# Set-up operations on VectorE merged and reordered, one GpSimd operation split in four, in an attention-and-FFN layer

### Which function is being tuned?

```python
# x: (4, 1024, 512) float32; 16 heads of 32, 4 memory banks; FFN hidden size 2048
mod = (silu(c) @ wmod).reshape(4, 6, 1, 512)
sa, ca, ga, sb, cb, gb = mod[:, 0], ..., mod[:, 5]
ga = (2 * (ga >= 0) - 1) * maximum(abs(ga), 0.25)      # gb likewise
h = layernorm(x) * (1 + ca) + sa
sigma_q = elu(h @ Wq.T, per head) + 1
a = einsum('bhsd,nhde->bnhse', sigma_q, memories) / clip(sigma_q . memory_norms, 1e-6, None)
a = a * (memory_norms.sum(axis=(1, 2)) >= 1e-6)        # per bank: active or not
combined = einsum('nbhse,hn->bhse', a, softmax(bank_weights, axis=-1))
x = x + ga * (combined @ Wo.T)
h = layernorm(x) * (1 + cb) + sb
x = x + gb * (sparsify_2to4(silu(h @ w_gate) * (h @ w_up)) @ w_down)
```

### Which lines change?

VectorE: the gate table is made in two operations instead of eight, the gated memory table in four operations (one per group of 32 rows, all four blocks `k` at once) instead of sixteen. The layer-norm statistics of the second tile leave their place after the first subtile's scaling: two of four go between sigma's second and third group, the other two, with their aggregation and variance, between the signs of the gates and the operation that makes `gates`. GpSimd: the low half of the output weights is made in four operations of 512 columns instead of one of 2048, with one signal after the last.

```diff
@@ GpSimd
-            nc.gpsimd.tensor_tensor(wo_lo[:], h2_full[:], wo_hi[:].bitcast(F32), ALU.subtract).then_inc(wa_lo, 1)
+            for g in range(K):
+                ins = nc.gpsimd.tensor_tensor(wo_lo[:, g], h2_full[:, g], wo_hi[:, g].bitcast(F32), ALU.subtract)
+            ins.then_inc(wa_lo, 1)
@@ VectorE
-            for pair in range(PAIR * K):
-                ins = nc.vector.tensor_tensor(gate_cols[:, pair],
-                                              bank_sb[:, PAIR * pair:PAIR * (pair + 1)].rearrange("p h n -> p n h"),
-                                              active_sum[:].unsqueeze(2).broadcast_to([P, NB, PAIR]), ALU.mult)
+            by_head = gate_cols.rearrange("p b n h -> p b h n")
+            for h in range(PAIR):
+                ins = nc.vector.tensor_tensor(by_head[:, :, h], bank_sb[:, h::PAIR],
+                                              active_sum[:].unsqueeze(1).broadcast_to([P, PAIR * K, NB]), ALU.mult)
             link(ins)
             sigma_of(0, 0)
-            for k in range(K):
-                for hh in range(HG):
-                    rows = slice(DH * hh, DH * hh + DH)
-                    pair, h = hh // PAIR, hh % PAIR
-                    ins = nc.vector.tensor_tensor(mem_bd[rows, k, :, h, :], mem_raw[rows, k],
-                                                  gated(rows, PAIR * k + pair, h), ALU.mult)
+            for hh in range(HG):
+                rows = slice(DH * hh, DH * hh + DH)
+                pair, h = hh // PAIR, hh % PAIR
+                gated = gate_cols[rows, pair::PAIR, :, h].unsqueeze(3).broadcast_to([DH, K, NB, DH])
+                ins = nc.vector.tensor_tensor(mem_bd[rows, :, :, h, :], mem_raw[rows], gated, ALU.mult)
             ins.then_inc(mem_bd_ready, 1)
             sigma_of(0, 1)
+            dve.wait_ge(x_in[place(1)], 16)
+            for s in (0, 1):
+                ln_stats(1, 0, s, bn1_done)
             sigma_of(0, 2)
             dve.wait_ge(mem_hi_ready, 1)
             nc.vector.tensor_tensor(mem_lo[:], xn2[:, :, 0:NB * HALF], mem_hi[:].bitcast(F32),
...
                 nc.vector.tensor_scalar(gate_sign[:, i], bank[4 + i][:, 0:P], 0.0, 0.5, ALU.is_ge,
                                         ALU.subtract).then_inc(gate_sign_done, 1)
+            for s in (2, 3):
+                ln_stats(1, 0, s, bn1_done)
+            dve.wait_ge(bn1_done, 8)
+            ln_aggregate(1, 0, ag1_done)
+            ln_variance(0)
             dve.wait_ge(gate_sign_done, 2)
             dve.wait_ge(gate_abs_done, 2)
...
                 if first:
                     invert_norms(u, 0, first)
                     scale_banks(u, 0, first)
-                    x_wait()
-                    stats(0, 1, 2, 3)
-                    dve.wait_ge(bn1_done, 8)
-                    ln_aggregate(t + 1, 0, ag1_done)
-                    ln_variance(0)
```

More of the change, by code:

```diff
@@ L870, in _ @@
                 "p (b n h) -> p b n h", n=NB, h=PAIR)
-            def gated(rows, blk, h):
-                return gate_cols[rows, blk, :, h].unsqueeze(2).broadcast_to([DH, NB, DH])
             for hh in range(HG):
```

### What does the profiler show before the change?

One profiled execution on the slowest core, in us unless ns is written; L12 is line 12 of the kernel. 1 busy time (PEld: TensorE's weight loads), 2 busy tenths in 40 slices (PEclk: granted clock), 3 DMA queues, 4 the chain that ended last, 5 costly groups with the idle time before them and its releaser, 6 DMA issues.

```text
span 1415.6 us, 18994 instructions
## 1 busy us (share of the span) xinstructions
PE 1381.5 (98%) x6998; PEld 1147.0 (81%) x6998; DVE 877.4 (62%) x1275; ACT 507.5 (36%) x797; POOL 560.7 (40%) x395
## 2 busy tenths in 40 slices
PE   7999999998999999999999999999999999999998
PEld 5788888887788888888888888788888888888887
DVE  6787777778594645455555656574545555564637
ACT  5466676665633222222122234342222212222211
POOL 1755665666073313132331346471313133132312
PEclk9799999999999999999999999999999999999999
DMA  6303112213420202011010302230201101020102
GB/s 247 121 30 119 72 77 89 89 59 120 178 97 1 97 0 96 30 67 63 33 67 30 126 30 97 90 126 1 97 29 67 64 33 67 30 96 0 67 0 97
DMA packets 24127, 102.44 MB, mean 72 GB/s; under 512 B 2688, under 2 KB 3232, under 8 KB 14496
## 3 DMA queue, kind: packets, MB, share of 16 engines
q1 hardware_dynamic: 24096, 102.05, 19.4%
HBM read 68.47 MB, written 33.57 MB: 72 GB/s over the span
## 4 chain that ended last, share of the span: by engine, by line
PE 83%; DVE 10%; ACT 3%; issue 2%; DMA 1%; POOL 0%; SPq 0%; ACTq 0%; DVEq 0%
PE bank L1150 26%; PE bank L1152 25%; PE bank L1151 25%; PE bank L1224 2%; PE bank L1174 2%; DVE banks_r L968 1%; PE bank L1205 1%; DVE h_abs L1095 1%; DVE ln_raw L798 1%; PE bank L1234 1%; DVE pair_lo L1077 1%; ACT h_full L528 1%; DMA x_ring<-in_x_dram 1%; DVE both_of L1080 1%; DVE x_ring L931 0%
## 5 line engine op out<-in xcount | busy, mean ns | idle before, releaser
L1054 DVE TENSOR_TENSOR h_act<-bank,silu_g 128x512 f32<-128x512 f32 x128 | 88.0, 690 | 403.4 <-PE bank L1152 382.2
L462 POOL TENSOR_TENSOR hs_lo<-h_abs,hs_hi 128x512 fp32r<-128x512 f32 x124 | 170.0, 1400 | 378.6 <-ACT hs_hi L691 378.6
L412 POOL TENSOR_TENSOR h_lo<-h_raw,h_hi 128x512 fp32r<-128x512 f32 x64 | 124.7, 1976 | 233.7 <-ACT h_hi L674 233.7
L1150 PE MATMUL bank<-h_hi,up_w_hi 128*128 128x512 f32 x512 | 199.7, 390 | 3.6 <-POOL up_w_lo L456 2.0
L1150 PE MATMUL bank<-h_hi,gate_w_hi 128*128 128x512 f32 x512 | 199.7, 390 | 0.6 <-ACT silu_g L706 0.5
L1152 PE MATMUL bank<-h_hi,gate_w_lo 128*128 128x512 f32 x512 | 199.2, 389 | 0.0
L1152 PE MATMUL bank<-h_hi,up_w_lo 128*128 128x512 f32 x512 | 199.2, 389 | 0.0
L1151 PE MATMUL bank<-h_lo,up_w_hi 128*128 128x512 f32 x512 | 199.2, 389 | 0.0
L1151 PE MATMUL bank<-h_lo,gate_w_hi 128*128 128x512 f32 x512 | 199.2, 389 | 0.0
L706 ACT ACTIVATE silu_g<-bank 128x512 f32<-128x512 f32 x128 | 76.0, 596 | 329.3 <-PE bank L1152 329.3
L1150 PE MATMUL bank<-down_w_hi,hs_hi 128*128 128x512 f32 x496 | 192.9, 389 | 0.0
(11 more groups left out here) (142 smaller groups left out, 2442.7 us busy)
## 6 DMA issues: line engine op xcount, KB each, us to landing
h_raw<-h2T_scratch SPq DMA_DIRECT2D x16, 1024.0 KB, 4.8
x_ring<-in_x_dram SPq DMA_DIRECT2D x8, 1024.0 KB, 5.5
x_scratch<-x_ring SPq DMA_DIRECT2D x8, 1024.0 KB, 3.9
h2T_scratch<-h_full SPq DMA_DIRECT2D x8, 1024.0 KB, 3.9
over_x<-x_scratch SPq DMA_DIRECT2D x8, 1024.0 KB, 4.8
acc_scratch<-over_x SPq DMA_DIRECT2D x8, 1024.0 KB, 3.9
over_x<-acc_scratch SPq DMA_DIRECT2D x8, 1024.0 KB, 4.9
out_dram<-over_x SPq DMA_DIRECT2D x7, 1024.0 KB, 3.9
```

The costliest lines, as they stand in the source:

```text
L412: nc.gpsimd.tensor_tensor(h2_lo[:, k], h2_raw[:, k], h2_hi[:, k].bitcast(F32), ALU.subtract).then_inc(h2_lo_done, 1)
L462: nc.gpsimd.tensor_tensor(hs_lo[:, j], h_abs[:, j], hs_hi[:, j].bitcast(F32), ALU.subtract).then_inc(hs_lo_done, 1)
L1054: nc.vector.tensor_tensor(h_act[:, cc, j], bank[2 * (j % 2) + 1][:], silu_g[:, j % 2], ALU.mult).then_inc(h_done, 1)
L1150: nc.tensor.matmul(out_, stat[0], mov[0], start=start, stop=False)
```

### What were the times without the change?

| what | value |
|---|---|
| time, median of 3 (lowest to highest) | 1416.51 us (1416.03 to 1418.0) |
| profiled execution's own time / its span | 1417.38 us / 1415.6 us |
| busy share PE, DVE, ACT, POOL | 98%, 62%, 36%, 40% |
| chain that ended last, share by engine | PE 83%, DVE 10%, ACT 3%, issue 2%, DMA 1% |
| load of a `wmod` block into `xn2`, issue to landing | 7.0 us |

### What did the forecast say?

The prediction took TensorE to bound the run, waiting in set-up for VectorE and a load. Tables 1.9 us and the removed 0.79 us wait sum to 2.7 us; clock adds 1.5 us: 1412.3 us, range 1408.5 to 1415.5 us.

### Faster or slower?

The kernel needs nearly the same time, 0.31% less.

| | before | after |
|---|---|---|
| median of the comparison | 1416.58 us (1415.69 to 1418.0) | 1413.12 us |
| ratio, 95% interval | | 0.9969 [0.9961, 0.9977] |
| profiled execution, time / span | 1417.38 / 1415.6 us | 1413.54 / 1411.7 us |

By the ratio the change saves 0.31%, 4.4 us (3.3 to 5.5); by the medians of the table it is 3.5 us, and with 1412.44 us it is 4.1.

The account below looks back on a forecast made before the run.

Parts of the forecast that it names:

- the stretch is paced by TensorE's waits, and time saved there stays: Set-up, about 23 to 62 us: TensorE waits for VectorE and a load, so time saved shifts all that follows.
- the tables, forecast to bring 1.9 us: VectorE's memory tables: low half 1.9 us earlier, ending TensorE's 2.58 us wait and releasing the load; TensorE gains 1.9 us.
- 2.8 forecast: VectorE's memory tables: four operations of 512 elements at 0.68 us should take 2.8 us, against sixteen taking 5.5 us.
- the prediction named only the load: After the low half of the tables: it releases the load whose product runs at 43.44 us, about 7 us after release.
- the 0.8 us wait before the third norms: TensorE's 0.79 us wait at 50.84 us goes: statistics move to idle time, gates no longer sit 4.52 us behind GpSimd.
- the sum of 2.7 us: TensorE in the set-up: 1.9 us from the tables plus the removed 0.79 us wait, before any clock gain.
- the clock, put at 1.5 us: TensorE's half clock in the set-up: later fall, earlier return as the 50 us gap is gone; likeliest 1.5 us.
- the forecast of 1412.3 us: Whole kernel: predicted time 1412.3 us, range 1408.5 to 1415.5 us; chance 0.68 of being faster by over 0.2%.
- The forecast slowdown path: Clock falls near 42 us, stays low as long; costs 2 us or more, time 1416.0 us or slightly above; no own chance.
- up to 5 us: TensorE's clock in the set-up: upper end of the gain from a shorter half-clock stretch, likeliest 1.5 us.

### Why was the prediction right, and where its working was off?

- The main cause of the gain. Two things happened, and both traces and times show them. First, the low half of the memory tables was ready 1.8 us earlier: with the tables alone merged the kernel took 1415.35 us beside 1416.64 (1.3 us less; 0.3 to 3.0 by the interval). Second, TensorE's wait of 0.8 us before the third norms went away: with that wait removed as well, by the moved statistics alone 1412.28 us, by the split of GpSimd's operation alone 1410.58 us; with everything but the merged tables it took 1414.12 us (2.5 us less than before; 1.6 to 4.4). **In the measured times this second part is the larger one: 3.1 and 4.8 us below the tables alone, in the same comparison, with intervals that do not overlap (0.9949 to 0.9977 and 0.9946 to 0.9974 against 0.9979 to 0.9998). In the places of single profiled executions it is the other way round: merging the tables alone brings the first transpose of `combined` forward by 2.0 us, and the removed wait by 0.9 us more.**
- What makes a wait of 0.8 us worth 3 us or more is most likely the clock, and this is not shown. Of the 32 comparable runs of the four kernels without that wait (the whole change, with GpSimd's operation whole, with the statistics put back, without the merged tables), the eleven with a mean granted clock of 0.994 or more took 1409.71 to 1410.79 us and all others 1411.35 to 1415.79 us. The kernel with the tables alone had no such run in ten (at most 0.993), the kernel before none in 47 (at most 0.992). Only one of the eleven has a trace, that without the merged tables: half clock for 6.8 us, back at 43.5 us, which is before the place where the wait would be. So why these runs need the wait gone stays open.
- Right: the stretch is paced by TensorE's waits, and time saved there stays. The stores of the first tile's result start at 95.95 us before and 92.50 after (3.45 us), those near the end at 1384.76 and 1380.91 (3.85 us).
- Right in size, short in its path: the tables, forecast to bring 1.9 us. Sixteen operations of 5.5 us became four of 2.7 us (2.8 forecast), VectorE was done with them 3.2 us earlier (29.41 instead of 32.59 us), and ScalarE's own order left 1.8 us of that. TensorE's wait for the low half fell from 2.58 to 0.60 us, the 1 MB load (6.9 us) was issued at 34.62 instead of 36.43 us, and the row behind it started 1.88 us earlier. With the tables alone merged, counted from the row of `ga`, that row came 2.1 us and the first transpose 2.0 us earlier; with everything but the tables, the row stood where it was before. But the prediction named only the load. The chain that set the third norms before ran through VectorE (gates operation, first scaling, statistics), and it started from the same low half; it was the chain with the tables alone too. The load took its place only when the wait at VectorE was gone.
- Right in size: the 0.8 us wait before the third norms is gone, and the sum of 2.7 us is what the first transpose shows (52.57 to 49.84 us). But the prediction booked the move of the statistics and the split of GpSimd's operation together for it. Either is enough: with GpSimd's operation whole again VectorE sat 4.54 us on the gates and the transpose did not move; with the statistics back in their place it did not move either.
- Right in direction, with a reason that no trace bears out: the clock, put at 1.5 us. The fall came later (40.35 instead of 37.65 us) and the return earlier (54.0 instead of 58.13 us). The return was forecast to come earlier because the gap near 50 us is gone; yet with the tables alone merged, where a gap of 0.89 us was still there, it came at 53.9 us. Most of the half clock that went away had lain ahead of the row that waits for the load, where it cost nothing. Behind that row it is 58.1 - 43.4 = 14.7 us before and 54.0 - 41.6 = 12.4 us after, and the two profiled executions differ by 3.44 - 2.73 = 0.7 us through it. The medians leave more, 1416.58 - 1412.44 - 2.7 = 1.4 us. That the forecast of 1412.3 us is so close to 1412.44 us, the median of the twelve runs that the ratio compares, is partly luck: these twelve differ by 5 us among themselves.
- The forecast slowdown path (the clock falls only while the load is awaited and stays low for as long as before) came half true. The fall did come in the wait for the load, but the half clock then lasted 13.7 us and not 20.5. The forecast price of the whole half-clock stretch, "up to 5 us", is about right: with TensorE kept busy by dummy products during its wait the changed kernel took 1409.8 us, 3.3 us less, and its second transpose came 4.7 us earlier.
- Left over: 0.4 us of the 3.85 us near the end arise between 333 and 355 us, where the change does nothing. Both profiled executions have a second stretch at half clock there, from 341.4 to 348.3 us before and from 337.3 to 344.1 us after. It falls on slightly different work; that this is the 0.4 us is not shown, and it is within the spread of single runs.

### What carries over to other kernels?

Before merging small operations, follow what their result waits for next and what it releases. Here 3.2 us saved on VectorE became 1.8 us behind ScalarE's rounding, and these 1.8 us arrived at TensorE because both a 7 us load and VectorE's own later work hung on them. When two edits both remove the same wait, test each without the other; one of them may be free to drop. Compare times as well as places: one profiled execution put the tables first, the medians put the removed wait first. A wait of 2.6 to 3.1 us of TensorE had a second price here, the time at half clock that followed it, and filling it with dummy products is worth a try once one knows what one of them takes.

### What did the runs show of the hardware?

- A VectorE operation with two inputs in SBUF waited for the end of the GpSimd operation that was running. The gates operation took 4.52 us when it started at 39.90 us against an operation of 4.53 us that had started at 39.62, and 1.29 us when it started at 38.09 us against a piece of 1.3 us that had started at 37.81. It took 0.41 us when it started at 41.05 us, just before the end of a piece that had started at 39.84 (the change without the merged tables). Each time it ended about 0.3 us behind the GpSimd operation. The Trainium skill, "SBUF — State Buffer", section "Who interferes with whom", has this as a lock held for the whole instruction; the traces agree.
- Splitting a GpSimd operation costs: 5.15 us in four pieces against 4.53 us in one.
- Sixteen operations of 32x128 took 0.28 us each undisturbed and four of 32x512 took 0.68 us each, so quadrupling the length cost 0.40 us. From 0.28 = a + b and 0.68 = a + 4b, the fixed part a of an operation is about 0.15 us, an estimate. One of the sixteen took 1.28 us beside GpSimd's work.
- TensorE's clock fell to 1.2 GHz (0.50) at 37.65 us before, behind a wait of 2.58 us that had ended at 36.46, and at 40.35 us after, inside the wait of 3.08 us; it did not fall behind the wait of 0.60 us. With the waits of the kernel before filled to fit it fell at 48.6 us, behind waits of 0.29, 0.84 and 0.23 us between 44.6 and 48.0 us. It came back after 3.4 us (there), 6.8 us (without the merged tables), 13.7 us (after) or 20.5 us (before), though TensorE was busy most of that time; after the change it had been busy without a gap for 12.4 us (41.56 to 54.0 us). I had not expected such a range. Runs of the changed kernel differ by up to 5 us, and with its wait filled by 1.7 us at most. The Trainium skill, "TensorE: Matmul & The Clock Gate", section "What's actually happening", says that the moment of the switch depends on the run; that bears on the spread of the runs, though a return as late as 20.5 us is more than that, and no run here shows its reason.
